# One transposition for the rank rows of two slot tiles, and rank rows stored once

## The diff under test

The doubled store goes: `rh_scratch` has R1 = 64 columns per token. The gathers of two slot tiles fill the two halves of one `hwn` buffer, so that one transposition turns both: tile a of the pair comes out on partitions a*64 to a*64+63. ScalarE then writes it to both partition halves of `hwh` (four copies of 64 partitions x 128), and VectorE writes `hwl` in four subtractions, behind a wait for all four copies. The turn is moved from the even slot tiles to the odd ones (the first two pairs aside), one slot tile earlier relative to its use.

```diff
+def turn_after(s):
+    m = 1 if s == 0 else (s + 1) // 2 + 1 if s % 2 else NX
+    return m if m < NX // 2 else None
...
-    rhs = nc.dram_tensor("rh_scratch", (NB + SLOTS, C, 2 * R1), F32, kind="Internal").ap()
+    rhs = nc.dram_tensor("rh_scratch", (NB + SLOTS, C, R1), F32, kind="Internal").ap()
...
-        hwT_ps = bank(7)[:, 0:2 * P].rearrange("p (a r) -> p a r", a=2)
+        hwT_ps = bank(7)[:, 0:P]
...
-                                 rhl[h * C:(h + 1) * C, 0:2 * R1]).then_inc(rh_out, 16)
+                                 rhl[h * C:(h + 1) * C, 0:R1]).then_inc(rh_out, 16)
...
-            for s in range(NX):
-                if s >= HRING:
-                    pool.wait_ge(hwT_done, (s - HRING) // 2 + 1)
-                pool.indirect_dma_start(
-                    hwn[s % HRING][:, :], None, rhs[0:NB, :, :].rearrange("b c z -> (b c) z"),
-                    bass.IndirectOffsetOnAxis(ap=rows[:, s:s + 1], axis=0)).then_inc(hwn_in[s % HRING], 16)
+            for m in range(NX // 2):
+                if m >= HRING:
+                    pool.wait_ge(hwT_done, m - HRING + 1)
+                for a in range(2):
+                    s = 2 * m + a
+                    pool.indirect_dma_start(
+                        hwn[m % HRING][:, a * R1:(a + 1) * R1], None, rhs[0:NB, :, :].rearrange("b c z -> (b c) z"),
+                        bass.IndirectOffsetOnAxis(ap=rows[:, s:s + 1], axis=0)).then_inc(hwn_in[m % HRING], 16)
...
-                act.activation(hwh[:, m % 2, :, :], hwT_ps, ACT.Copy).then_inc(hwh_done, 1)
+                for a, half in ((0, 0), (0, 1), (1, 1), (1, 0)):
+                    act.activation(hwh[half * R1:(half + 1) * R1, m % 2, a, :], hwT_ps[a * R1:(a + 1) * R1, :],
+                                   ACT.Copy).then_inc(hwh_done, 1)
...
-                tt(rhl[:, 0:2 * R1].rearrange("p (a r) -> p a r", a=2), bcast(rh_ps[:, 0:R1], 1, 2),
-                   bcast(rht[:, 0:R1], 1, 2), ALU.add).then_inc(rhl_ready, 1)
-                tt(rhl[:, 2 * R1:Z2], rh_ps[:, R1:Z1], rht[:, R1:Z1], ALU.add).then_inc(rhl_ready, 1)
+                tt(rhl[:, 0:Z1], rh_ps[:, 0:Z1], rht[:, :], ALU.add).then_inc(rhl_ready, 2)
...
-                dve.wait_ge(hwh_done, m + 1)
-                tt(hwl[:, m % 2, :, :], hwT_ps, hwh[:, m % 2, :, :].bitcast(F32), ALU.subtract
-                   ).then_inc(hwl_done, 1)
+                dve.wait_ge(hwh_done, 4 * m + 4)
+                for a in range(2):
+                    rs = slice(a * R1, (a + 1) * R1)
+                    for half in range(2):
+                        tt(hwl[half * R1:(half + 1) * R1, m % 2, a, :], hwT_ps[rs, :],
+                           hwh[rs, m % 2, a, :].bitcast(F32), ALU.subtract).then_inc(hwl_done, 1)
...
-                if s % 2 == 0 and s + 2 < NX:
-                    hw_low(s // 2 + 1)
+                if turn_after(s) is not None:
+                    hw_low(turn_after(s))
...
-                    pe.wait_ge(hwl_done, m)
-                for a in range(2):
-                    s = 2 * m + a
-                    pe.wait_ge(hwn_in[s % HRING], 16 * (s // HRING) + 16)
-                    last = pe.transpose(hwT_ps[:, a, :], hwn[s % HRING][:, 0:2 * R1], ident[:, :])
-                last.then_inc(hwT_done, 1)
+                    pe.wait_ge(hwh_done, 4 * m)
+                    pe.wait_ge(hwl_done, 4 * m)
+                pe.wait_ge(hwn_in[m % HRING], 32 * (m // HRING) + 32)
+                pe.transpose(hwT_ps, hwn[m % HRING][:, 0:2 * R1], ident[:, :]).then_inc(hwT_done, 1)
...
-                pe.wait_ge(hwl_done, s // 2 + 1)
+                pe.wait_ge(hwh_done, 2 * s + 2)
+                pe.wait_ge(hwl_done, 2 * s + 2)
...
-                if s % 2 == 0 and s + 2 < NX:
-                    turn_hw(s // 2 + 1)
+                if turn_after(s) is not None:
+                    turn_hw(turn_after(s))
```

More of the change, by code:

```diff
@@ L495, in store_pair @@
                     sp.dma_start(rhs[bass.ds(home[h], 1), :, :].rearrange("b c z -> (b c) z"),
-                                 rhl[h * C:(h + 1) * C, 0:2 * R1]).then_inc(rh_out, 16)
+                                 rhl[h * C:(h + 1) * C, 0:R1]).then_inc(rh_out, 16)
                     sp.dma_start(sides[bass.ds(home[h], 1), :, :].rearrange("b c z -> (b c) z"),
-                                 rhl[h * C:(h + 1) * C, 2 * R1:Z2]).then_inc(rh_out, 16)
+                                 rhl[h * C:(h + 1) * C, R1:Z1]).then_inc(rh_out, 16)
             sp.dma_start(rawb[:, 0, 0:BODY // 2], baseT[0, :, 0:BODY // 2]).then_inc(rawb_in, 16)
@@ L930, in _ @@
                 act.activation(dl[s % DRING][:, 512:1024], delta_ps(s, 1), ACT.Copy).then_inc(dl_act, 1)
-                if s % 2 == 0 and s + 2 < NX:
-                    hw_high(s // 2 + 1)
+                if turn_after(s) is not None:
+                    hw_high(turn_after(s))
                 for t, n in mixed(s):
```

## The computation

```python
w = weight[adapter_ids]                        # a 1024x1024 adapter per sequence
y = einsum('bij,bkj->bik', x, w)               # 64 sequences of 64 tokens
base_out   = einsum('bsi,oi->bso', y, base_w) + base_b
res_hidden = einsum('bsi,ri->bsr', y, A)       # 64 ranks per token
probs = softmax(einsum('bsi,ei->bse', y, router_w))
topw, topi = top_k(probs, 2); topw /= sum(topw) + 1e-6
combine = sum(one_hot(topi, 16) * topw, axis=-2)
delta = einsum('bse,bsr,eor->bso', combine, res_hidden, B)
out = x + base_out + delta * 0.5
```

## Where the time went without the edit

| | before |
|---|---|
| median of 3 runs | 1096.02 us |
| lowest, highest | 1095.88, 1102.93 us |
| span of the profiled execution | 1096.3 us |
| PE busy | 1073.9 us (98%) |
| DVE busy | 671.4 us (61%) |
| ACT busy | 500.0 us (46%) |
| POOL busy | 221.3 us (20%) |
| stretch 711 to 851 us (expert stage): PE busy | 136.28 of 140.00 us |
| the same: DVE, ACT | 73.10, 73.35 us |
| the same: DMA share | 0.91, 340 GB/s |
| one transposition of the gathered rows (L1801), median | 272 ns |

### Its profile

How to read it: one execution, slowest core, us unless ns; L and a number is a source line. 1 busy time by engine, 2 the same in 40 slices (tenths; PEclk the granted TensorE clock), 3 DMA queues, 4 the chain that set the end, 5 groups by cost and what they waited for, 6 DMA issues and landing times.

```text
span 1096.3 us, 21631 instructions
## 1 busy us (share of the span) xinstructions
PE 1073.9 (98%) x5844; PEld 916.5 (84%) x5845; DVE 671.4 (61%) x1231; ACT 500.0 (46%) x1021; POOL 221.3 (20%) x354
## 2 busy tenths in 40 slices
PE   8999999999998999999999999999999999999997
PEld 7999888888887888888888888877777888888887
DVE  5878833845738457564546597655555467666766
ACT  1122123835738356564546652145555435344544
POOL 2211010201102011110111000265553322222220
PEclk9999999999999999999999999999999999999999
DMA  8698583773938549573676352289999999999995
GB/s 308 240 335 313 208 335 102 243 267 115 364 133 266 216 161 315 197 270 112 236 252 212 100 146 89 88 309 349 355 349 353 338 399 363 340 359 336 330 344 200
DMA packets 126125, 283.57 MB, mean 259 GB/s; under 512 B 28146, under 2 KB 35570, under 8 KB 124146
## 3 DMA queue, kind: packets, MB, share of 16 engines
q1 hardware_dynamic: 96592, 180.59, 46.6%
q0 software_dynamic: 29216, 102.25, 26.3%
q10 hardware_dynamic: 258, 0.01, 0.0%
HBM read 181.50 MB, written 101.29 MB: 258 GB/s over the span
## 4 chain that ended last, share of the span: by engine, by line
PE 81%; DMA 6%; SPq 4%; DVE 3%; issue 2%; ACT 2%; DVEq 0%; ACTq 0%
PE psum L1566 18%; PE psum L1568 17%; PE psum L1567 17%; PE psum L1577 5%; PE psum L1694 4%; DMA xp<-act_scratch 3%; PE psum L1815 3%; PE psum L1816 3%; PE psum L1686 3%; PE psum L1712 2%; PE psum L1714 2%; SPq L548 2%; PE psum L1695 2%; PE psum L1824 1%; DMA xg<-xT 1%
## 5 line engine op out<-in xcount | busy, mean ns | idle before, releaser
L1566 PE MATMUL psum<-base_hi,xp_hi 128*128 128x512 f32 (+3 forms) x520 | 204.0, 392 | 2.7 <-DVE xp_lo L1280 2.7
L1567 PE MATMUL psum<-base_lo,xp_hi 128*128 128x512 f32 (+3 forms) x520 | 198.4, 381 | 0.0
L1568 PE MATMUL psum<-base_hi,xp_lo 128*128 128x512 f32 (+3 forms) x520 | 198.3, 381 | 0.0
L1566 PE MATMUL psum<-w,xp_hi 128*128 128x512 f32 x448 | 181.2, 404 | 0.1
L1568 PE MATMUL psum<-w,xp_lo 128*128 128x512 f32 x448 | 176.9, 395 | 0.0
L1567 PE MATMUL psum<-w,xp_hi 128*128 128x512 f32 x448 | 176.6, 394 | 0.0
L699 POOL DMA_DIRECT2D raw<-w1T x112 | 59.1, 528 | 413.9 <-DVE w L1144 392.5
L1144 DVE TENSOR_TENSOR w<-raw,w 128x1024 fp32r<-128x1024 f32 x112 | 131.9, 1219 | 11.4 <-issue 5.3
L877 ACT ACTIVATE xp_hi<-xp 128x256 fp32r<-128x256 f32 x124 | 50.6, 415 | 154.1 <-PE psum L1568 137.7
L1566 PEld LDWEIGHTS psum<-base_hi,xp_hi 128*128 128x128 f32 x520 | 97.8, 188 | 25.8 <-DVE xp_lo L1280 4.8
L1568 PEld LDWEIGHTS psum<-base_hi,xp_lo 128*128 128x128 f32 x520 | 97.8, 188 | 18.2
(11 more groups left out here) (293 smaller groups left out, 1958.3 us busy)
## 6 DMA issues: line engine op xcount, KB each, us to landing
raw<-w1T POOLq DMA_DIRECT2D x120, 512.0 KB, 6.7
delta_scratch<-dl SPq DMA_DIRECT2D x80, 512.0 KB, 4.1
xp<-act_scratch SPq DMA_DIRECT2D x74, 256.0 KB, 3.1
act_scratch<-yT SPq DMA_DIRECT2D x72, 256.0 KB, 2.5
act_scratch<-x1g SPq DMA_DIRECT2D x16, 1024.0 KB, 5.4
x1t<-act_scratch SPq DMA_DIRECT2D x64, 256.0 KB, 4.8
out<-x1t SPq DMA_DIRECT2D x62, 256.0 KB, 5.2
xg<-xT SPq DMA_DIRECT2D x15, 1024.0 KB, 8.9
```

The source lines that it names most:

```text
L1566: mm(out, a_hi, b_hi, start=start, stop=False, skip_group_check=True)
L1567: mm(out, a_hi, b_lo, start=False, stop=False, skip_group_check=True)
L1568: return mm(out, a_lo, b_hi, start=False, stop=stop, skip_group_check=True)
```

## Expected

The prediction took TensorE to bound the expert stage: the mean period per pair grows from 3.42 to about 4.1 us, 0.69 us more, 27 us over 39 periods, less 5 us taken back, giving 1118 us, range 1100 to 1133.

## Timing with the edit

The kernel now needs 5.3% more time.

| | before | after |
|---|---|---|
| median | 1097.28 us (4 runs) | 1154.76 us (4 runs) |
| lowest, highest | 1095.88, 1102.93 us | 1154.72, 1157.83 us |
| span of the profiled execution | 1096.3 us | 1153.2 us |
| first to last start of a delta matmul (high part) | 712.6 to 854.5: 141.9 us | 713.0 to 911.7: 198.7 us |
| from there to the end of the span | 241.8 us | 241.5 us |

The ratio is 1.0531, 95% interval 1.0507 to 1.0556: slower by 57 us. The expert stage alone grew, by 56.8 us of the 56.9 that the spans differ. What lies ahead of it and behind it has the length it had.

What follows compares the result with a forecast made beforehand.

Steps and rivals of the forecast that it cites:

- TensorE bounds the stage and is delayed through the eviction: Expert stage: TensorE hardly waits before; after, it waits about 0.6 us per pair for VectorE's delta eviction behind the subtractions.
- the extra delay in every second pair: Expert stage, VectorE: the split of the next tile's operands falls behind the subtractions, about 0.35 us more.
- the length of the short operations: Expert stage: ScalarE's four copies take 0.88 us if overlapping, to 813.23; VectorE's subtractions hand over to the eviction at 814.08.
- The overlap of 0.08 us: VectorE starts the next instruction 0.08 us before the last has ended; ScalarE's copies were assumed to overlap likewise.
- The rest behind it: TensorE, from the end of the eviction to the next transposition: 1.16 us as before.
- The 5 us taken back: Total time: 5 us off for delta-store waits that a slower stage no longer has, and for the smaller traffic.
- The gains that were counted: One transposition fewer per pair, 0.11 us, about 4 us over 40 pairs; halved rank bytes and one addition, not setting the pace.
- The rival on the other side: Eight short copies start every 0.14 us or less, VectorE is back in time: 1092 us; no chance of its own given.

## Looking back

### Why the direction was right and the size wrong

The change halves TensorE's transpositions and turns one ScalarE copy and one VectorE subtraction per pair of slot tiles into four and four. The kernel became slower by 57 us (1097.28 to 1154.76 us, ratio 1.0531), where 1118 us, in 1100 to 1133, had been forecast.

**The main cause.** The eight short operations run one after the other, and VectorE's eviction of the next slot tile's delta stands behind them in its queue; TensorE may not write the bank until that eviction has ended. The chain per pair is 0.31 + 1.16 + 0.03 + 1.25 + 0.03 + 0.70 + 0.13 us from the transposition to the freed bank and 1.20 us to the next transposition, 4.81 us where the pair had taken 3.42. Two runs bear it out. With every operation of the change kept and only the order on VectorE and ScalarE altered, so that the eviction comes first, the kernel took 1100.93 us, 1.0027 times the kernel before, and nothing waited for that eviction any more. With nothing of the change but the split into eight operations, it took 1155.07 us, close to the whole change, though TensorE waits there first for the subtractions (40.9 us in 39 waits) and then for the eviction.

**That TensorE bounds the stage and is delayed through the eviction: right.** Its wait for the eviction went from 1.0 to 54.3 us in the expert stage. The place, the order of the links and the extra delay in every second pair, where VectorE's split of the base operands falls into the chain, were as forecast (forecast 0.35 us, measured 0.46).

**The step that failed: the length of the short operations.** It was put so: four copies take 0.88 us "if they overlap as VectorE's do", and the subtractions 0.85 up to the eviction's start. Single lengths were right (0.27 and 0.29 us against 0.28 and 0.283), but none overlapped the next: 1.16 us, and 1.31 us with the gaps ahead of and behind the subtractions. That is 0.28 + 0.46 us a pair. The overlap of 0.08 us had been read from one pair of neighbours that both worked on all 128 partitions, and was carried over to neighbours that change between the partition halves. The order decides that: the eight operations grouped by partition half instead of alternating took 0.90 and 1.01 us, and the kernel with the split alone took 1134.72 instead of 1155.07 us. In the changed kernel each operation differs from the one before it in the half that it reads or in the half that it writes, and none overlapped.

The Trainium skill, page "VectorE: DVE Perf Modes", section "Two Vector instructions with no wait between them", has a model of this: a Vector instruction is held until all earlier ones have ended when one of its inputs starts in another group of 32 partitions than the first input of the last instruction that read the same memory (SBUF or PSUM), or its output in another group than the last output into that memory. The traces agree for VectorE: the three subtractions behind the first of the changed kernel were held, and so were the operand split and the eviction behind them, while the second eviction, 128 partitions like the one before it, started before the first had ended (two took 1.29 us at 0.70 for one). The page states it for VectorE; here ScalarE's copies behaved alike (0.90 us for four grouped by half, 1.16 for four alternating).

**Smaller terms.** The forecast left out the 0.13 us from the eviction's end to TensorE's start. The rest behind it took 1.20 us, not 1.16. The operand split in every second pair added 0.46 us, not 0.35, so 0.05 on average, and the eviction took 0.70, not 0.69. The terms 0.28 + 0.46 + 0.13 + 0.04 + 0.05 + 0.01 make 0.97 us a pair; the forecast had rounded its period up by 0.04, which leaves 0.93, 36 us over 39 pairs: 1118 + 36 is 1154. The agreement to 1 us is closer than these terms allow, as two of the 39 gaps of the changed kernel are far shorter than 4.81 us (4.05 and 2.85) and its last pair ends later.

**The 5 us taken back: about the right size, by luck.** They were put down to waits on the delta stores that a slower stage no longer has. The 40 transpositions of the kernel before span 139.5 us where 39 periods of 3.42 make 133; six gaps are long, five of about 4.2 us and one of 4.83, and no gap of the changed kernel stands out like these. Only the last is a wait on a store (TensorE stood still 1.0 us for an eviction that waited for a store). In the other five TensorE waited for the operand split `xp_lo` on VectorE (2.7 us in five waits), which the forecast did not have among its terms.

**The gains that were counted.** The dropped transposition is in the chain of the changed kernel: ScalarE starts 0.31 us after the transposition, where it was 0.42 with two. Two kernels with the same eight operations and the turn at the even slot tiles, one with two transpositions per pair and doubled rows, one with one and single rows, took 1155.07 and 1150.75 us, 4.3 apart. With the eviction first the gain shows in part: 13 of 39 gaps between transpositions are 3.29 to 3.36 us, but the stage took 142.0 us, as before (141.9), with small waits of TensorE in the other pairs. VectorE's busy time there rose from 73 us in a stretch of 140 to 106 in one of 142; that this makes the small waits is likely and not shown. Storing the rank rows once took 3.8 MB off the traffic and nothing off the time: before and behind the expert stage the lengths are the same within 0.4 us. Turning the rows behind the odd slot tiles cost about 4 us: with the turn back at the even slot tiles the changed kernel took 1150.75 us.

**The rival on the other side,** eight operations starting every 0.14 us or less, was far off: they start every 0.29 and 0.32 us.

### What to carry to other kernels

When one large operation is cut into several small ones, count the queue: what stands behind them on that engine, who waits for it, and whether it can go first. Here putting the eviction first was worth 54 us of 57. Take the start-to-start interval, not the length, for a row of short operations, and take it from neighbours of the same kind: operations that kept their partitions overlapped by 0.07 to 0.10 us here, those that changed them did not. If partitions must change, group the operations so that they change as seldom as possible.

### What the hardware showed that was not expected

- Four copies of 64 partitions x 128 on ScalarE took 1.16 us when each began on another half than the last, and 0.90 us with one change among them: 0.13 us for each change avoided. Four such subtractions on VectorE took 1.25 and 1.01 us: 0.12 us each.
- 64 partitions cost as much as 128: 0.29 us for a 64x128 subtraction, 0.28 for a 128x128 addition on VectorE.
- The effect reaches the next operation as well. Behind the last subtraction on the upper half, the 128-partition operand split and the eviction each started 0.03 us after the end of the one before, where the same two overlapped by 0.08 in the kernel before. Both start at partition 0, so the neighbour alone does not decide. With the eviction between the subtractions and the split (the changed kernel with its turn at the even slot tiles), the split started 0.03 us after the eviction's end and the next eviction overlapped the split by 0.08 us. That fits with each memory being counted apart: the split reads SBUF, the eviction PSUM.
